# A fused attention and expert layer on eight cores: the four column groups of the value products hold two key tiles times two shares of the queries

## The chip, the cores and the metric

The kernel runs on all 8 cores of one Trainium2 chip, each with its own share of the work and no exchange between them. The metric is device time in microseconds (us) of the slowest core. One execution was also profiled, on every core; rows below are from its slowest core, core 2.

## What is computed

The reference normalises `x` (2 sequences of 2048 tokens, 128 features), and adds to `x` an attention of 16 heads of 8 features and a feed-forward layer with 8 experts, of which the two best by the gate count:

```python
xn = _layernorm(x, axis=-1)
q = _split_heads(query @ q_w.T + q_b, h) / scale        # 16 heads of 8
scores = jnp.einsum('bhqd,bhkd->bhqk', q, k)
attn = jax.nn.softmax(scores.astype(jnp.float32), axis=-1)
ctx = jnp.einsum('bhqk,bhkd->bhqd', attn, v)
out = ctx @ out_w.T + out_b
x = x + attention(xn) + ffn(xn)
```

Each core takes 512 queries of one sequence (a quarter) and all 2048 keys of it. The output is 512 x 128 per core.

## The kernel before

After a first part (statistics, projections, the split of queries and keys into three bf16 parts, the experts), the attention runs as 128 **steps** `t`, 8 per head `h` (`h, s = divmod(t, STEPS)`), each over two key tiles of 128 keys. The program of each engine is written out by hand, and engines meet by semaphores. In one step TensorE (PE) issues, in this order:

- **max scores** (L835, `max_scores`): two matmuls of 512 columns for a head two ahead, into one of two buffers of `psM`. VectorE (DVE) reduces each buffer to row maxima (L558) and, once per head, joins them (L564).
- **scores** (L891, `scores`): two matmuls of 512 queries, one for each key tile, into a ring of three PSUM banks (five from step `TAIL` = 114 on, when no max scores are left). ScalarE (ACT) takes the exponential of each (L714) into `probs`, a ring of 12 slots. A score waits until its bank was read, so `scores(n)` waits for exponential `n - 3`.
- **products** (L912, `products`): `probs` times values into the bank `psO`. The value weights are only 30 columns wide, so four matmuls stand side by side in four groups of 32 columns of the array and write to four groups of 32 partitions of `psO`. A **block** is two steps' four key tiles, one to a column group; it takes the first 256 queries at step 2u + 3 and the other 256 at step 2u + 4 (`due_at`, `PV_LAG` = 3, `queries`). The inputs are fp32, and each such matmul shows as two rows in the profile.
- **visit** (L851, at `s == VISIT` = 3): turns the cut row maxima of the next head into rows, in the 12 leading partitions of a group of `psO`. ACT reads them out (L679, `read_rows`, between the two exponentials of its step), and POOL sends them by DMA into `qM` (L437).

Two heads (a pair) add into `psO`. After a pair ACT **saves** all of it to SBUF (L703, `save`, 128 x 512), ahead of the exponentials of step `s == PV_LAG` of the next pair's first head; the next pair's first products wait for that (`acc_saved`). POOL then adds the four groups in five operations of 30 x 512 (L421 to L430, `sum_groups`), and SP's queue sends the sums on (L333, L336, `place_heads`). For the last but one pair DVE does the sum (L575 to L583). The last pair is saved in two halves (L722) and multiplied straight with `end_w`, whose four groups of rows hold the same weights (L953, L956).

POOL's program is one queue too: `cut(h)` (L403 to L409), which the visit waits for, stands behind `sum_groups`.

Of the kernel before, what the change touches and what calls it, by code (L numbers as in the profile page):

```python
# [28 lines left out]
P = 128  # L29
D = 128  # L30
# [45 lines left out]
PV_LAG = 3  # L76
NPB = 12
PG = 4
STORES = ((0, 2), (2, H))
# [3 lines left out]
def key_tile(s, half):  # L83
# [9 lines left out]
    "w_end": (("end_w", 2 * D + 2),),  # L93
# [10 lines left out]
def due_at(t):  # L104

    return divmod(t - PV_LAG, 2) if t >= PV_LAG else None

# [17 lines left out]
def program(nc, io):  # L125
    with ExitStack() as ctx:
# [20 lines left out]
        end_w = weight("end_w")  # L147
# [59 lines left out]
        moved_done, sums_step, sums_ready = sem("moved_done"), sem("sums_step"), sem("sums_ready")  # L207
# [21 lines left out]
        queries = [slice(i * TQ // 2, (i + 1) * TQ // 2) for i in range(2)]  # L229
        out_bank = [psM[:, 0, i, :].rearrange("p (j d) -> p j d", j=GT) for i in range(2)]  # L230
# [19 lines left out]
        def group(t, g):  # L250

            return t[32 * g:32 * g + VROWS, :]
# [4 lines left out]
        def _(sp):  # L257
# [68 lines left out]
            def place_heads(p):  # L326

                sp.wait_ge(sums_ready, p + 1)
# [25 lines left out]
        def _(pool):  # L354
# [60 lines left out]
            def sum_groups(p):  # L415

                src, out = acc[p % 2], sums[p % 2]
                pool.wait_ge(acc_saved, p + 1)
                if p >= 1:
                    pool.wait_ge(sums_ready, p)  # L420
                pool.tensor_copy(group(moved[0], 0), group(src, 1)).then_inc(moved_done, 1)  # L421
                pool.tensor_copy(group(moved[1], 2), group(src, 3)).then_inc(moved_done, 1)
                pool.wait_ge(moved_done, 2 * p + 2)
                pool.tensor_tensor(group(moved[0], 0), group(src, 0), group(moved[0], 0), ALU.add).then_inc(sums_step, 1)  # L424
                pool.tensor_tensor(group(moved[1], 0), group(src, 2), group(moved[1], 2), ALU.add).then_inc(sums_step, 1)  # L425
                pool.wait_ge(sums_step, 2 * p + 2)
# [41 lines left out]
        def _(dve):  # L468
# [105 lines left out]
            dve.wait_ge(sums_ready, last)  # L574
            dve.tensor_copy(group(moved[0], 0), group(src, 1)).then_inc(moved_done, 1)  # L575
            dve.tensor_copy(group(moved[1], 2), group(src, 3)).then_inc(moved_done, 1)
            dve.wait_ge(moved_done, 2 * last + 2)
            dve.tensor_tensor(group(moved[0], 0), group(src, 0), group(moved[0], 0), ALU.add).then_inc(sums_step, 1)
            dve.tensor_tensor(group(moved[1], 0), group(src, 2), group(moved[1], 2), ALU.add).then_inc(sums_step, 1)
            dve.wait_ge(sums_step, 2 * last + 2)  # L580
            dve.wait_ge(dens_placed[last % 2], 16 * (last // 2))
            dve.wait_ge(heads_placed[last % 2], 16 * 2 * (last // 2))
            dve.tensor_tensor(out[:], group(moved[0], 0), group(moved[1], 0), ALU.add).then_inc(sums_ready, 1)  # L583
# [27 lines left out]
        def _(act):  # L611
# [86 lines left out]
            def save(p):  # L698

                act.wait_ge(pv_done, (p + 1) * 2 * (KT // PG))  # L700
                if p >= 2:
                    act.wait_ge(sums_ready, p - 1)
# [16 lines left out]
            act.wait_ge(pv_done, PAIRS * 2 * (KT // PG))  # L719
            act.wait_ge(sums_ready, PAIRS - 2)  # L720
            for i in range(2):
                act.copy(acc[(PAIRS - 1) % 2][:, queries[i]], psO[:, queries[i]]).then_inc(last_saved, 1)  # L722
# [8 lines left out]
        def _(pe):  # L731
# [162 lines left out]
            def products(u, qs):  # L894

                h, i = divmod(u, KT // PG)
                pe.wait_ge(exp_done, PG * (u + 1))
                first, last = h % 2 == 0 and i == 0, h % 2 == 1 and i == KT // PG - 1
                if i == 0 and qs.start and h + 1 < H:
                    pe.wait_ge(m_rows_ready, h + 2)  # L900
                if u == 0 and not qs.start:
# [4 lines left out]
                if first and h and not qs.start:  # L906
                    pe.wait_ge(acc_saved, h // 2)
                for g in range(PG):
                    n = PG * u + g
                    s = n // 2 % STEPS  # L910
# [3 lines left out]
                if qs.stop == TQ:  # L914
                    mm.then_inc(pv_done, 1)
# [7 lines left out]
            for t in range(NSTEP):  # L923
# [9 lines left out]
                if due_at(t) is not None:  # L933
                    u, i = due_at(t)
                    products(u, queries[i])
                    if s == VISIT and h + 1 < H:
                        visit(h + 1)
# [9 lines left out]
            for j in range(GT):  # L947
                if j % 2 == 0:
                    pe.wait_ge(last_saved, j // 2 + 1)
                tokens = acc[(PAIRS - 1) % 2][:, j * P:(j + 1) * P]  # L950
                if j >= 2:
                    pe.wait_ge(even_ready, j - 1)
                pe.matmul(even_bank[j], tokens, end_w[:, 0:D + 2], start=True, stop=True).then_inc(even_projected, 1)  # L953
                if j >= 2:
                    pe.wait_ge(odd_ready, j - 1)
                pe.matmul(odd_bank[j], tokens, end_w[:, D + 2:], start=True, stop=True).then_inc(odd_projected, 1)  # L956
# [47 lines left out]
```

## Time and profile before

| | |
|---|---|
| runs, slowest core | 207.53, 207.57 and 207.77 us, median 207.57 |
| the profiled execution | 207.84 us; its span, first to last instruction, on core 2: 205.9 us |
| other cores' spans | 204.6 to 205.8 us |
| granted TensorE clock | 0.995 to 1.000 of full speed (2.4 GHz) on every core |
| PE busy | 191.7 us, 93% |
| DVE busy | 177.2 us, 86% |
| ACT busy | 165.1 us, 80% |
| POOL busy | 85.3 us, 41% |

The profiled execution stands 0.27 us above the median of the three runs; 1.9 us of its time lie outside the span. A matmul's end is modelled, and matmuls overlap, so for PE the distances between starts say more than durations. DVE and ACT instructions overlap their neighbours a little as well.

### The profile page before, as it was taken

How to read it: one execution, taken by the hardware profiler on the slowest of the kernel's cores; microseconds unless marked ns; L12 is line 12 of the kernel's file. 1: busy time of each engine (PE TensorE's matmuls, PEld its weight loads, DVE VectorE, ACT ScalarE, POOL GpSimd, SP SyncE). 2: the span in 40 equal slices, each digit the busy share in tenths (PEclk: the TensorE clock that was granted, in tenths of full speed). 3: DMA queues.
4: the chain of work that ended last, by engine and by line, in shares of the span. 5: the costliest groups of instructions: out<-in, count | busy, mean ns of one | idle time of the engine just before them, and what ended most of it. 6: DMA issues, size and time to landing. Idle time of an engine off the chain costs nothing.

```text
span 205.9 us, 4831 instructions; the slowest of 8 cores (204.6 to 205.9 us)
## 1 busy us (share of the span) xinstructions
PE 191.7 (93%) x1754; PEld 75.1 (36%) x1755; DVE 177.2 (86%) x239; ACT 165.1 (80%) x328; POOL 85.3 (41%) x172
## 2 busy tenths in 40 slices
PE   6998899999899899989998998999899989989992
PEld 6864632345233223223332332333233323322351
DVE  4768579888899999999999999999999999935822
ACT  3187624326999999999999999999999999999952
POOL 1640392376414175219414821762294148212003
PEclk9999999999999999999999999999999999999998
DMA  5853459960050404314140000000000000000001
GB/s 122 172 176 69 105 155 298 272 143 3 4 115 14 105 4 117 84 48 99 35 115 4 0 17 3 1 13 4 0 4 19 0 1 3 16 0 17 5 0 51
DMA packets 12780, 12.43 MB, mean 60 GB/s; under 512 B 2484, under 2 KB 11796, under 8 KB 12756
## 3 DMA queue, kind: packets, MB, share of 16 engines
q1 hardware_dynamic: 11588, 11.88, 22.3%
q8 instruction: 14, 0.23, 0.5%
q0 software_dynamic: 1024, 0.11, 0.4%
q10 hardware_dynamic: 144, 0.13, 0.2%
q14 instruction: 10, 0.08, 0.1%
HBM read 7.16 MB, written 4.19 MB: 55 GB/s over the span
## 4 chain that ended last, share of the span: by engine, by line
PE 67%; DVE 9%; ACT 8%; issue 7%; DMA 3%; SPq 3%; POOL 2%; POOLq 0%; ACTq 0%; DVEq 0%
PE psO L912 25%; PE psM L835 15%; PE psE L891 11%; DVE pmax L558 7%; ACT probs L714 5%; PE psO L776 3%; PE psE L860 3%; ACT x L703 2%; SPq L289 2%; DMA qM<-m_rows 2%; PE psO L867 2%; PE psE L769 2%; DMA kM<-k_slots 1%; PE psO L860 1%; PE psM L759 1%
## 5 line engine op out<-in xcount | busy, mean ns | idle before, releaser
L558 DVE TENSOR_REDUCE pmax<-psM 128x1 f32<-128x1024 f32 x128 | 148.3, 1218 | 5.8 <-PE psM L835 4.9
L714 ACT ACTIVATE probs<-psE 128x512 f32<-128x512 f32 x244 | 130.8, 599 | 4.8 <-PE psE L891 1.9
L912 PE MATMUL psO<-probs,v_aug 128*30 128x256 f32 (+1 forms) x1016 | 81.2, 392 | 4.8 <-ACT x L703 4.6
L891 PE MATMUL psE<-qM,kM 51*128 51x512 bf16 x244 | 50.7, 379 | 1.2 <-ACT probs L714 1.1
L835 PE MATMUL psM<-kM,qM 48*128 48x512 bf16 x256 | 49.9, 386 | 1.5 <-DMA kM<-k_slots 1.3
L437 POOL DMA_DIRECT2D qM<-m_rows x32 | 18.0, 565 | 44.3 <-ACT m_rows L679 44.1
L912 PEld LDWEIGHTS psO<-probs,v_aug 128*30 128x30 f32 x1016 | 19.9, 106 | 39.8 <-issue 26.1
L835 PEld LDWEIGHTS psM<-kM,qM 48*128 48x128 bf16 x256 | 12.3, 92 | 53.2 <-issue 29.3
L891 PEld LDWEIGHTS psE<-qM,kM 51*128 51x128 bf16 x244 | 21.3, 94 | 15.0 <-ACT probs L714 8.3
L403 POOL CAST m_parts<-rowmax 128x4 bf16<-128x4 f32 x16 | 2.9, 183 | 29.1 <-DVE rowmax L564 26.2
L686 ACT ACTIVATE hs<-psE,w_ffn 128x512 f32<-128x512 f32 x6 | 4.0, 686 | 7.7 <-PE psE L860 4.7
L776 PE MATMUL psO<-ident 128*128 128x128 f32 x36 | 6.7, 373 | 1.6 <-POOL ident L359 1.6
L430 POOL TENSOR_TENSOR sums<-x 30x512 f32<-30x512 f32 x6 | 7.7, 1290 | 0.5
L424 POOL TENSOR_TENSOR x<-x 30x512 f32<-30x512 f32 x6 | 7.6, 1260 | 0.5
L465 POOL TENSOR_TENSOR xn<-xn 128x128 f32<-128x128 f32 x4 | 1.8, 452 | 14.4 <-ACT xn L726 14.4
L425 POOL TENSOR_TENSOR x<-x 30x512 f32<-30x512 f32 x6 | 7.6, 1261 | 0.4
L413 POOL TENSOR_TENSOR hT<-hs 128x512 f32<-128x512 f32 x4 | 5.1, 1270 | 5.8 <-ACT hs L686 5.7
L776 PEld LDWEIGHTS psO<-ident 128*128 128x128 f32 x36 | 6.5, 285 | 1.6 <-POOL ident L359 1.6
L714 ACT ACTIVATE probs<-psM 128x512 f32<-128x512 f32 x12 | 6.8, 635 | 0.0
L860 PE MATMUL psE<-amT,w_ffn 128*128 128x512 f32 x12 | 6.8, 644 | 0.0
L382 POOL TENSOR_TENSOR am<-ga,mask 128x512 f32<-128x512 f32 x2 | 2.1, 1057 | 10.2 <-DVE mask L541 6.9
L679 ACT CAST m_rows<-psO 12x128 bf16<-12x128 f32 x15 | 3.8, 256 | 3.0 <-PE psO L851 2.9
(124 smaller groups left out, 159.0 us busy)
## 6 DMA issues: line engine op xcount, KB each, us to landing
kM<-k_slots SPq DMA_DIRECT2D x32, 96.0 KB, 2.7
qM<-q_slots SPq DMA_DIRECT2D x16, 96.0 KB, 2.7
k_slots<-parts SPq DMA_DIRECT2D x4, 336.0 KB, 3.7
x<-in_x SPq DMA_DIRECT2D x4, 256.0 KB, 5.2
k_slots<-parts SPq DMA_DIRECT2D x4, 224.0 KB, 3.7
w_ffn<-in_w_ffn SPq DMA_DIRECT2D x1, 834.0 KB, 9.6
qM<-m_rows POOLq DMA_DIRECT2D x32, 3.0 KB, 1.7
k_slots<-parts SPq DMA_DIRECT2D x4, 112.0 KB, 4.1
```

The costliest lines, as they stand in the source:

```text
L413: pool.tensor_tensor(hT[:, f, :], hs[f % 2][0][:], hs[f % 2][1][:], ALU.add).then_inc(h_ready, 1)
L424: pool.tensor_tensor(group(moved[0], 0), group(src, 0), group(moved[0], 0), ALU.add).then_inc(sums_step, 1)
L425: pool.tensor_tensor(group(moved[1], 0), group(src, 2), group(moved[1], 2), ALU.add).then_inc(sums_step, 1)
L430: pool.tensor_tensor(out[:], group(moved[0], 0), group(moved[1], 0), ALU.add).then_inc(sums_ready, 1)
L437: pool.dma_start(qM[r:r + NPART, h, :].rearrange("n (t q) -> n t q", q=P), m_rows[h % 2][:]).then_inc(rows_loaded[h % 2], 16)
L558: dve.tensor_reduce(pmax[:, h % 2, qt, c:c + 1], psM[:, m % 2, :, :], AX.XY, ALU.max).then_inc(m_done, 1)
L714: act.activation(probs[:, n % NPB, :], ring(n), ACT.Exp).then_inc(exp_done, 1)
L776: pe.matmul(dst[:, 0:P], ident[:], ident[:], start=True, stop=True)
L835: mm = pe.matmul(psM[:, m % 2, half, :], qM[rows, h, qt * P:(qt + 1) * P], kM[rows, h, c * G:(c + 1) * G], start=True, stop=True)
L860: pe.matmul(z_bank(f), lora_b[:, f * P:(f + 1) * P], amT[s][:], start=False, stop=(s == 1), skip_group_check=True).then_inc(z_ready, 1)
L891: pe.matmul(ring(n), kM[rows, h, s * P:(s + 1) * P], qM[rows, h, :], start=True, stop=True).then_inc(scores_ready, 1)
L912: mm = pe.matmul(psO[32 * g:32 * g + VROWS, qs], v_aug[:, key_tile(s, n % 2), h // 2, w0:w0 + VROWS], probs[:, n % NPB, qs], start=first a ...
```

## The change

A block becomes one step's two key tiles, and the four column groups hold two key tiles times two shares of the queries (`NQ` = 2): group `2 * half + q` takes key tile `half` and share `q`. A share is not a half of the row but every other stretch of 128 queries (`share`: 0 to 127 and 256 to 383, or 128 to 255 and 384 to 511), so the moving operand is read in two stretches. All of a pair's sums lie in 256 columns of `psO`.

```diff
-PV_LAG = 3
+PV_LAG = 2
+NQ = 2
+HQ = TQ // NQ
-    return divmod(t - PV_LAG, 2) if t >= PV_LAG else None
+    return range(t - PV_LAG if t > PV_LAG + 1 else 0, t - PV_LAG + 1) if t > PV_LAG else ()
+        def share(t, q):
+            return t.rearrange("p (a b c) -> p b a c", a=GT // NQ, b=NQ)[:, q]
+        tiled = lambda t: t.rearrange("p (a c) -> p a c", a=GT // NQ)
...
-                pool.tensor_copy(group(moved[0], 0), group(src, 1)).then_inc(moved_done, 1)
-                pool.tensor_copy(group(moved[1], 2), group(src, 3)).then_inc(moved_done, 1)
-                pool.tensor_tensor(group(moved[0], 0), group(src, 0), group(moved[0], 0), ALU.add).then_inc(sums_step, 1)
-                pool.tensor_tensor(group(moved[1], 0), group(src, 2), group(moved[1], 2), ALU.add).then_inc(sums_step, 1)
-                pool.tensor_tensor(out[:], group(moved[0], 0), group(moved[1], 0), ALU.add).then_inc(sums_ready, 1)
+                for q in range(NQ):
+                    pool.tensor_copy(group(moved[q], q), group(src, NQ + q)).then_inc(moved_done, 1)
+                for q in range(NQ):
+                    pool.wait_ge(moved_done, NQ * p + q + 1)
+                    pool.tensor_tensor(share(out[:], q), group(src, q), group(moved[q], q), ALU.add).then_inc(sums_ready, 1)
...
-                act.copy(acc[p % 2], psO[:]).then_inc(acc_saved, 1)
+                act.copy(acc[p % 2][:, 0:HQ], psO[:, 0:HQ]).then_inc(acc_saved, 1)
...
-                        act.wait_ge(pv_done, (n - NPB) // PG + 1)
+                        act.wait_ge(pv_done, (n - NPB) // 2 + 1)
...
-            for i in range(2):
-                act.copy(acc[(PAIRS - 1) % 2][:, queries[i]], psO[:, queries[i]]).then_inc(last_saved, 1)
+            for i in range(GT // NQ):
+                act.copy(acc[(PAIRS - 1) % 2][:, i * P:(i + 1) * P], psO[:, i * P:(i + 1) * P]).then_inc(last_saved, 1)
...
-                pe.wait_ge(exp_done, PG * (u + 1))
+                pe.wait_ge(exp_done, 2 * (u + 1))
-                if i == 0 and qs.start and h + 1 < H:
+                if s == VISIT - PV_LAG + 1 and h + 1 < H:
                     pe.wait_ge(m_rows_ready, h + 2)
-                    mm = pe.matmul(psO[32 * g:32 * g + VROWS, qs], v_aug[:, key_tile(s, n % 2), h // 2, w0:w0 + VROWS],
-                                   probs[:, n % NPB, qs], start=first and not qs.start, stop=last, skip_group_check=True)
+                    mm = pe.matmul(tiled(psO[32 * g:32 * g + VROWS, 0:HQ]), v_aug[:, key_tile(s, half), h // 2, w0:w0 + VROWS],
+                                   share(probs[:, (2 * u + half) % NPB, :], q), start=first, stop=last, skip_group_check=True)
...
-            products(NSTEP // 2 - 2, queries[1])
+            products(NSTEP - 2)
-            products(NSTEP // 2 - 1, slice(0, TQ))
+            products(NSTEP - 1)
```

DVE's sum of the last but one pair changes as POOL's does. `end_w` doubles to 260 columns per share (zeros where a group of rows belongs to the other share), and the four token tiles at the end use two saved tiles, each with both shares' weights.

On PE, where products begin (step 3), before; L912 is the products, L851 the visit, L835 the max scores, L891 the scores:

```order
L905 MATMUL psO<-ones_bf,zeros_bf 128x512 [waits y_read,ones_set,v_zeroed,exp_done]
L912 MATMUL psO<-probs,v_aug 30x256 x4
L851 MATMUL psO<-ident_bf,m_parts 12x128 [waits consts,cut_ready]
L835 MATMUL psM<-kM,qM 128x512 [waits m_done,k_loaded1_1]
L835 MATMUL psM<-kM,qM 128x512
L891 MATMUL psE<-qM,kM 128x512 [waits exp_done] x2
L912 MATMUL psO<-probs,v_aug 30x256 [waits m_rows_ready,exp_done]
```

and with the change (L917, L857, L841 and L897 in its numbering):

```order
L911 MATMUL psO<-ones_bf,zeros_bf 128x512 [waits y_read,ones_set,v_zeroed,exp_done]
L917 MATMUL psO<-probs,v_aug 30x256 x4
L917 MATMUL psO<-probs,v_aug 30x256 [waits exp_done]
L917 MATMUL psO<-probs,v_aug 30x256 x3
L857 MATMUL psO<-ident_bf,m_parts 12x128 [waits consts,cut_ready]
L841 MATMUL psM<-kM,qM 128x512 [waits m_done,k_loaded1_1]
L841 MATMUL psM<-kM,qM 128x512
```

Two blocks stand at step 3 in place of half a block of four key tiles; from step 4 on each step has four products, as before.

On PE at the end, from the second products behind the last step's scores (L921 and L776 are the projection of the other pairs and a warm-up matmul), before:

```order
L912 MATMUL psO<-probs,v_aug 30x256 [waits exp_done]
L912 MATMUL psO<-probs,v_aug 30x256 x3
L921 MATMUL psM<-w_ffn,rest 128x128 [waits ctxA_ready]
L776 MATMUL psM<-ident 128x128
L912 MATMUL psO<-probs,v_aug 30x512 [waits exp_done]
L912 MATMUL psO<-probs,v_aug 30x512 x3
```

and with the change:

```order
L917 MATMUL psO<-probs,v_aug 30x256 [waits exp_done]
L917 MATMUL psO<-probs,v_aug 30x256 x3
L925 MATMUL psM<-w_ffn,rest 128x128 [waits ctxA_ready]
L782 MATMUL psM<-ident 128x128
L917 MATMUL psO<-probs,v_aug 30x256 [waits exp_done]
L917 MATMUL psO<-probs,v_aug 30x256 x3
```

The last block has half the columns.

On ACT between the visits of the second and of the third head (L714 the exponentials, L703 the save, L679 the reading of the rows), before:

```order
L679 CAST m_rows0<-psO 12x128 [waits rows_loaded0,visited]
L714 ACTIVATE probs<-psE 128x512 [waits pv_done,scores_ready] x15
L703 COPY x<-psO 128x512 [waits pv_done]
L714 ACTIVATE probs<-psE 128x512 [waits pv_done,scores_ready]
L679 CAST m_rows1<-psO 12x128 [waits rows_loaded1,visited]
```

and with the change (L720, L709, L685):

```order
L685 CAST m_rows0<-psO 12x128 [waits rows_loaded0,visited]
L720 ACTIVATE probs<-psE 128x512 [waits pv_done,scores_ready] x13
L709 COPY x<-psO 128x256 [waits pv_done]
L720 ACTIVATE probs<-psE 128x512 [waits pv_done,scores_ready] x3
L685 CAST m_rows1<-psO 12x128 [waits rows_loaded1,visited]
```

The save is half as long and stands two exponentials, one step, earlier, while the reading of the rows stays where it was.

## Rows read from the trace of the kernel before

**Rows 1.** Timeline of DVE, 91 to 125 us: start us, us, engine, line, operation, tiles [idle before].

```profile
91.83 4.64 DVE L558 TENSOR_REDUCE pmax<-psM 128x1 f32<-128x1024 f32 x4 [0.27 <-PE psM L835]
...
96.58 9.14 DVE L558 TENSOR_REDUCE pmax<-psM 128x1 f32<-128x1024 f32 x8
...
105.83 9.38 DVE L558 TENSOR_REDUCE pmax<-psM 128x1 f32<-128x1024 f32 x8
...
115.33 9.14 DVE L558 TENSOR_REDUCE pmax<-psM 128x1 f32<-128x1024 f32 x8
```

**Rows 2.** Timeline of PE, 88.6 to 93.8 us, around one save.

```profile
88.69 0.38 PE L891 MATMUL psE<-qM,kM 51*128 51x512 bf16 x2
89.00 0.64 PE L912 MATMUL psO<-probs,v_aug 128*30 128x256 f32 x8
...
89.80 0.38 PE L891 MATMUL psE<-qM,kM 51*128 51x512 bf16 x2
90.81 0.64 PE L912 MATMUL psO<-probs,v_aug 128*30 128x256 f32 x8 [0.64 <-ACT x L703]
...
91.39 0.39 PE L835 MATMUL psM<-kM,qM 48*128 48x512 bf16 x2
...
93.11 0.64 PE L912 MATMUL psO<-probs,v_aug 128*30 128x256 f32 x8
```

**Rows 3.** Timeline of ACT in the same stretch, 88 to 93.3 us.

```profile
90.08 0.59 ACT L703 COPY x<-psO 128x512 f32<-128x512 f32 x1
...
91.52 0.26 ACT L679 CAST m_rows<-psO 12x128 bf16<-12x128 f32 x1 [0.34 <-PE psO L851]
```

**Rows 4.** Timeline of PE, 79.3 to 84.8 us: visit in a head without a save.

```profile
80.69 0.38 PE L891 MATMUL psE<-qM,kM 51*128 51x512 bf16 x2
...
81.47 0.22 PE L851 MATMUL psO<-ident_bf,m_parts 128*12 128x128 bf16 x1
...
83.47 0.64 PE L912 MATMUL psO<-probs,v_aug 128*30 128x256 f32 x8
```

**Rows 5.** Timeline of PE, 196.2 to 200 us: the end.

```profile
196.32 1.07 PE L912 MATMUL psO<-probs,v_aug 128*30 128x256 f32 x16
...
197.96 1.06 PE L912 MATMUL psO<-probs,v_aug 128*30 128x512 f32 x8
198.96 0.49 PE L921 MATMUL psM<-w_ffn,rest 128*128 128x128 f32 x2
...
199.61 0.46 PE L953 MATMUL psE<-w_end,x 128*128 128x130 f32 x2
```

**Rows 6.** Groups by line and form, ACT: copies of 256 columns out of PSUM.

```profile
L722 ACT COPY x<-psO 128x256 f32<-128x256 f32 x2 | 0.6, 374 | 1.5 <-PE psO L912 1.5
```

**Rows 7.** Timeline of PE, 75 to 78.9 us: a head's first scores.

```profile
77.36 0.39 PE L891 MATMUL psE<-qM,kM 51*128 51x512 bf16 x2 [0.17 <-DMA qM<-m_rows]
```

**Rows 8.** Timeline of DVE, 50 to 55.5 us: where products begin.

```profile
54.00 2.36 DVE L558 TENSOR_REDUCE pmax<-psM 128x1 f32<-128x1024 f32 x2 [0.73 <-PE psM L835]
```

**Rows 9.** Timeline of ACT, 183 to 199.9 us.

```profile
183.71 0.59 ACT L703 COPY x<-psO 128x512 f32<-128x512 f32 x1
...
185.15 0.26 ACT L679 CAST m_rows<-psO 12x128 bf16<-12x128 f32 x1 [0.35 <-PE psO L851]
185.31 1.06 ACT L714 ACTIVATE probs<-psE 128x512 f32<-128x512 f32 x2
...
196.92 0.66 ACT L714 ACTIVATE probs<-psE 128x512 f32<-128x512 f32 x1
199.09 0.65 ACT L722 COPY x<-psO 128x256 f32<-128x256 f32 x2 [1.52 <-PE psO L912]
```

**Rows 10.** Timeline of PE, 192.9 to 194.5 us.

```profile
193.24 0.39 PE L891 MATMUL psE<-qM,kM 51*128 51x512 bf16 x2
193.71 0.64 PE L912 MATMUL psO<-probs,v_aug 128*30 128x256 f32 x8
```

**Rows 11.** Timeline of POOL, 77 to 82 us.

```profile
79.39 0.18 POOL L403 CAST m_parts<-rowmax 128x4 bf16<-128x4 f32 x1
```

More of the change, by code:

```diff
@@ L92 @@
     "w_ffn": (("wi", F), ("lora_B", F), ("wo", FC * D), ("bi", FC), ("out_w", D)),
-    "w_end": (("end_w", 2 * D + 2),),
+    "w_end": (("end_w", NQ * (2 * D + 2)),),
     "w_rows": (("gate_b", E), ("bo", D), ("out_b", D)),
@@ L146, in program @@
         wi, lora_b, bi, out_w = (weight(n) for n in ("wi", "lora_B", "bi", "out_w"))
-        end_w = weight("end_w")
+        end_w = weight("end_w").rearrange("p (q c) -> p q c", q=NQ)
         wo = weight("wo").rearrange("p (f d) -> p f d", f=FC)
@@ L250, in group @@
         def group(t, g):
-            return t[32 * g:32 * g + VROWS, :]
+            return tiled(t[32 * g:32 * g + VROWS, 0:HQ])
         block = ctx.enter_context(nc.Block())
@@ L326, in place_heads @@
             def place_heads(p):
-                sp.wait_ge(sums_ready, p + 1)
+                sp.wait_ge(sums_ready, NQ * (p + 1))
                 if p == PAIRS - 2:
@@ L573, in _ @@
             dve.wait_ge(acc_saved, last + 1)
[L574 to L580, printed above, removed]
+            dve.wait_ge(sums_ready, NQ * last)
+            for q in range(NQ):
+                dve.tensor_copy(group(moved[q], q), group(src, NQ + q)).then_inc(moved_done, 1)
             dve.wait_ge(dens_placed[last % 2], 16 * (last // 2))
             dve.wait_ge(heads_placed[last % 2], 16 * 2 * (last // 2))
-            dve.tensor_tensor(out[:], group(moved[0], 0), group(moved[1], 0), ALU.add).then_inc(sums_ready, 1)
+            for q in range(NQ):
+                dve.wait_ge(moved_done, NQ * last + q + 1)
+                dve.tensor_tensor(share(out[:], q), group(src, q), group(moved[q], q), ALU.add).then_inc(sums_ready, 1)
             for i in range(2):
@@ L892, in scores, with products @@
                           start=True, stop=True).then_inc(scores_ready, 1)
-            def products(u, qs):
-                h, i = divmod(u, KT // PG)
-                pe.wait_ge(exp_done, PG * (u + 1))
-                first, last = h % 2 == 0 and i == 0, h % 2 == 1 and i == KT // PG - 1
-                if i == 0 and qs.start and h + 1 < H:
+            def products(u):
+                h, s = divmod(u, STEPS)
+                pe.wait_ge(exp_done, 2 * (u + 1))
+                first, last = h % 2 == 0 and s == 0, h % 2 == 1 and s == STEPS - 1
+                if s == VISIT - PV_LAG + 1 and h + 1 < H:
                     pe.wait_ge(m_rows_ready, h + 2)
-                if u == 0 and not qs.start:
+                if u == 0:
                     pe.wait_ge(v_zeroed, 2)
@@ L905, in products @@
                     pe.matmul(psO[:], zeros_bf[:], ones_bf[:, 0:TQ], start=True, stop=True)
-                if first and h and not qs.start:
+                if first and h:
                     pe.wait_ge(acc_saved, h // 2)
                 for g in range(PG):
-                    n = PG * u + g
-                    s = n // 2 % STEPS
+                    half, q = divmod(g, NQ)
                     w0 = VODD * (h % 2)
-                    mm = pe.matmul(psO[32 * g:32 * g + VROWS, qs], v_aug[:, key_tile(s, n % 2), h // 2, w0:w0 + VROWS],
-                                   probs[:, n % NPB, qs], start=first and not qs.start, stop=last, skip_group_check=True)
-                if qs.stop == TQ:
-                    mm.then_inc(pv_done, 1)
+                    mm = pe.matmul(tiled(psO[32 * g:32 * g + VROWS, 0:HQ]), v_aug[:, key_tile(s, half), h // 2, w0:w0 + VROWS],
+                                   share(probs[:, (2 * u + half) % NPB, :], q), start=first, stop=last, skip_group_check=True)
+                mm.then_inc(pv_done, 1)
             def project_pairs(a, b):
@@ L932, in _ @@
                     second(FC - 1)
[L933 to L937, printed above, removed]
+                for u in due_at(t):
+                    products(u)
+                if s == VISIT and h + 1 < H:
+                    visit(h + 1)
                 if t in A_AT:
                     project_pairs(*A_AT[t])
-            products(NSTEP // 2 - 2, queries[1])
+            products(NSTEP - 2)
             project_pairs(2, 3)
             warm(psM[:, 0, 1, :], 1)
-            products(NSTEP // 2 - 1, slice(0, TQ))
+            products(NSTEP - 1)
             project_pairs(3, GT)
@@ L978 @@
     }
-    end_w = np.zeros((PG, 32, 2 * D + 2), np.float32)
+    end_w = np.zeros((PG // NQ, NQ, 32, NQ, 2 * D + 2), np.float32)
     for e in range(2):
         r, at = V0 + VW * e, e * (D + 2)
-        end_w[:, r:r + DH, at:at + D] = t(L0_attn_out_w)[D - 2 * DH + e * DH:][:DH]
-        end_w[:, r + DH, D + e] = 1.0
-    weights["end_w"] = end_w.reshape(P, 2 * D + 2)
+        for q in range(NQ):
+            end_w[:, q, r:r + DH, q, at:at + D] = t(L0_attn_out_w)[D - 2 * DH + e * DH:][:DH]
+            end_w[:, q, r + DH, q, D + e] = 1.0
+    weights["end_w"] = end_w.reshape(P, NQ * (2 * D + 2))
     lay = {name: c(np.concatenate([weights[n] for n, _ in parts_of], axis=-1)) for name, parts_of in PACKS.items()}
```

25 lines of the change are left out of this document (12 added, 13 removed).

## The prediction

> **What bounds the kernel now.** I read the busy shares first: PE 93%, DVE 86%, ACT 80%, with TensorE's clock granted at 0.995 or more throughout, so the clock is not in question. Then the timelines, engine by engine, over one pair of heads. In the long middle part (about 60 to 181 us) DVE's heads start at 96.58, 105.83 and 115.33 [rows 1]: 9.25 us, then 9.50 us, 18.75 us for a pair. A head without a wait is 9.25, so DVE alone would need 18.50 a pair; 0.25 is lost, and 0.27 of it shows as a gap that ends with PE's max scores.
>
> PE is what makes that gap. Its steps start 1.11 us apart (scores at 88.69 and 89.80), and the products follow the scores by 0.31 [rows 2]. Sixteen steps are 17.76 us. At the pair's end the products wait for ACT's save and start 1.01 after the scores (89.80 to 90.81), held for 0.70. From the scores of that step to the products two steps later it is 3.31 (89.80 to 93.11), where 2 x 1.11 + 0.31 = 2.53 would do: 0.78 lost for save and visit together. The save itself starts 0.28 after those scores, takes 0.59, and the products start 0.14 behind it; ACT then stands idle for 0.34 before it reads the visit's rows [rows 3]. In a head with a visit and no save the same distance is 2.78 (80.69 to 83.47) [rows 4]: 0.25 lost, because ACT, busy there, reads the rows between two exponentials, and a later score waits for one of these. PE's pair: 17.76 + 0.78 + 0.25 = 18.79, against 18.75 seen. So PE and the waits that meet on it bound the pair, and DVE is only 0.25 behind.
>
> **The change, part by part.**
>
> *Work of PE.* The number of product matmuls, their columns and their weight loads stay as they are, four of 256 columns in each step. I take them at the same time. The one new thing is that the moving operand comes in two stretches of 128. The nearest rows speak for no cost: two blocks of 256 columns take 1.07 and one of 512 takes 1.06 [rows 5], so cutting a stream into two instructions costs 0.01 per block. The other end is 0.09 a step: of a step's 1.11 the products have 0.58 (90.81 to 91.39) and the scores 0.31 [rows 2], which leaves 0.22 for the max scores, as long a stream as the scores; the 0.09 between these two is what PE pays for going over to another kind of matmul, and a broken stream should not cost more. I take nothing, since the 0.01 is the nearer case. The Trainium skill (Advanced Engine Details and Errata, section Memory Cachelines) says that any non-contiguous access pattern in PSUM significantly slows down matmuls. Here the output stays one stretch and only the SBUF operand is broken; by that sentence read widely the change loses, and that is a rival below.
>
> *Six saves in the middle.* A copy of 256 columns takes 0.374 on ACT [rows 6] against 0.59. The products would start 0.28 + 0.37 + 0.14 = 0.79 after the scores, held for 0.48 in place of 0.70. But the visit now comes one step after the save, when ACT is as busy as in a head without a save, so it costs its 0.25 [rows 4], which was nearly hidden behind the hold before (0.78 - 0.70 = 0.08). New loss: 0.48 + 0.25 = 0.73 against 0.78. That is **-0.05** a save, **-0.30** for six. The ends: no gain but the visit's new delay, +0.17 a save; or DVE's floor, -0.25 a save.
>
> *The first pair* also waits for the visit's rows: the first scores of a head wait for a DMA [rows 7], 0.17 idle. Since the rows leave up to 0.22 earlier beside the steps, I take **-0.10** here (0 to -0.17).
>
> *The start.* Step 3 now has two blocks. PE bounds there: DVE waits 0.73 for it [rows 8]. Sixteen product matmuls of the profile (two blocks) take 1.07 in place of 0.64 for eight [rows 5, 2]: **+0.43**, all of it on the path.
>
> *The end.* Last products: 512 columns take until 198.96, 1.00 after their start; a block of 256 has the next matmul 0.58 after its start [rows 2]. **-0.42**, if the last exponential does not hold them: it ends at 196.92 + 0.66 = 197.58, and they start at 197.96 [rows 5, 9]. The save of the last pair goes from 256 to 128 columns; between 512 and 256 columns it fell by 0.22, so another 0.11, but PE's projection and warm-up stand in front of the final matmuls at 199.61 anyway [rows 5]: **-0.03** (0 to -0.11).
>
> *The save in the tail.* After it ACT has no gap: 24 exponentials from 185.31 to 196.92, 0.48 each [rows 9]. Before, the save at 183.71 led to the exponential at 185.31. With the change it stands two exponentials of 0.48 earlier, at 182.74: products at 182.74 + 0.37 + 0.14 = 183.25, next scores 0.58 later at 183.83, products 184.14, rows read 0.71 behind these (90.81 to 91.52, [rows 2, 3]) at 184.85, exponential 0.16 later at 185.01. That is 0.30 less; where ACT is busy the exponential comes somewhat later, so I take **-0.20** (-0.10 to -0.30). PE has only 0.16 of room here (193.24 to 193.71 is 0.47 in place of 0.31 [rows 10]), so ACT passes it on.
>
> *Costed at nothing.* POOL's sum falls from five operations on 512 columns to four on 256, and `cut` no longer stands behind 5 us of it. It begins at 79.39 and the visit it feeds at 81.47 [rows 11, 4], so POOL was early enough already. DVE's own sum and SP's sending of the sums come earlier and nobody waits for them. Every step's products now wait for the second exponential of two steps before, in place of every other step's; its scores have waited for a later exponential already while the ring has three banks. In the tail, with five, this can hold PE but not ACT, which has four exponentials in hand. The larger `end_w` loads behind the loads that matter.
>
> Sum: +0.43 - 0.30 - 0.10 - 0.42 - 0.03 - 0.20 = **-0.62 us**, from the profiled 207.84 to 207.22, or from the median of 207.57, which is 0.27 lower, to **206.9** (206.95).
>
> **Rivals.** What a measurement of this kernel can tell from no change is 0.2%, 0.42 us.
>
> *A. DVE's floor is reached* (13%). If the visit's delay stays hidden as it was, PE's loss per pair is 0.48 + 0.08 + 0.25, its pair 18.57, and DVE's 18.50 takes over: -0.25 six times is -1.5 in place of -0.40: 205.9. For it: DVE is close behind. Against it: nothing holds PE back at the visit any more, so ACT will be busy.
>
> *B. Broken reads cost* (8%). If each product matmul loses a little where its stream jumps, the price is paid in all 128 steps. 0.01 a step [rows 5] is 1.3 us, 0.02 is 2.6 us and gives 209.5; from 0.008 a step the change is slower by over 0.2%. Against it: 1.07 beside 1.06. It ends slower.
>
> *C. The end gives nothing back* (15%). If the last products are held by the last exponential or by PE's own drain, the start's 0.43 stays: -0.62 + 0.45 = -0.17, 207.4. For it: only 0.38 lie between that exponential's end and the products. Against it: both move together.
>
> *D. The hold stays and the visit is added* (10%). If the products after a save wait as long as before, by ACT reaching the save later, while the visit costs its 0.25 in a step of its own, each pair is 0.17 longer: +1.0 in place of -0.30, so 208.2. It decides from a copy that saves under 0.1 us of hold. It ends slower too.
>
> **How the numbers follow.** The forecast has 54%, with 206.5 to 207.4 as its own range from the ends of its terms; some 37 of the 54 lie below 207.15. Faster by over 0.2%: 0.37 + 0.13 (A) = 0.50. Within: 0.17 + 0.15 (C) = 0.32. Slower: 0.08 + 0.10 = 0.18. The range of 205.8 to 208.3 takes in A's and D's values and leaves out B and the outer parts of A and D.
>
> **What would show it.** Right: product blocks still 0.64 long and steps 1.11 apart; products 0.79 behind the scores at a save; 2.78 around every visit; a pair of heads near 18.70; step 3 longer by 0.43; last products 0.57 long in place of 1.00; exponentials without a gap after the save in the tail. Wrong: product rows longer than 0.64 (B), a pair at 18.50 with PE waiting for DVE (A), the last block starting later relative to the last exponential (C), or products still 1.0 behind the scores at a save (D).

## The result and the profile after

The changed kernel took 206.38 us in the median of four runs (205.99 to 206.90), the kernel before 207.55 beside it: ratio 0.9943, 95% interval 0.9919 to 0.9967, so -1.17 us, with -0.7 and -1.7 as its bounds. The forecast was 206.9, a gain of 0.62. A second measurement, in the last series below, gave ratio 0.9921 (0.9908 to 0.9935), -1.7 us. The sign and the wide range held. The gain is about twice what was forecast, nearly three times in the second measurement, and both times (206.38 and 206.16) lie just below the 206.5 to 207.4 that the ends of the forecast's terms gave, between the forecast and rival A's 205.9.

The profiled execution of the changed kernel (206.9 us, span 205.1 on core 4) again shows the clock at 0.995 to 1.000 on every core. PE is busy for 192.7 us, DVE for 175.2, ACT for 163.9, POOL for 68.9 (85.3 before). The slowest core began its products 0.7 us later than core 2, and that start differs from core to core and from run to run. So I compare core 2 with core 2, and means over the eight cores.

The timeline of PE in the changed kernel, core 2, around one save (the answer to [rows 2]); L897 are scores, L917 products, L857 the visit:

```profile
88.52 0.38 PE L897 MATMUL psE<-qM,kM 51*128 51x512 bf16 x2
89.32 0.64 PE L917 MATMUL psO<-probs,v_aug 128*30 128x256 f32 x8 [0.42 <-ACT x L709]
89.89 0.39 PE L841 MATMUL psM<-kM,qM 48*128 48x512 bf16 x2
90.12 0.38 PE L897 MATMUL psE<-qM,kM 51*128 51x512 bf16 x2
90.43 0.64 PE L917 MATMUL psO<-probs,v_aug 128*30 128x256 f32 x8
90.88 0.22 PE L857 MATMUL psO<-ident_bf,m_parts 128*12 128x128 bf16 x1
...
92.76 0.64 PE L917 MATMUL psO<-probs,v_aug 128*30 128x256 f32 x8
```

And the visit in a head without a save (the answer to [rows 4]):

```profile
99.09 0.38 PE L897 MATMUL psE<-qM,kM 51*128 51x512 bf16 x2
...
99.86 0.22 PE L857 MATMUL psO<-ident_bf,m_parts 128*12 128x128 bf16 x1
...
101.88 0.42 PE L917 MATMUL psO<-probs,v_aug 128*30 128x256 f32 x4
```

The products stand 0.80 behind the scores at the save (88.52 to 89.32), where 1.01 was before and 0.79 was forecast. The first product block after it is 0.64 long, as before. Over the visit, from the scores at 90.12 to the products two steps later at 92.76, it is 2.64, where 2.53 would do: 0.11 lost, not the 0.25 that the forecast took. In the other head it is still 2.79 (99.09 to 101.88), so 0.26 lost.

ACT in the same stretch (L709 is the save, L685 reads the visit's rows):

```profile
88.80 0.38 ACT L709 COPY x<-psO 128x256 f32<-128x256 f32 x1
89.05 1.12 ACT L720 ACTIVATE probs<-psE 128x512 f32<-128x512 f32 x2
90.53 0.60 ACT L720 ACTIVATE probs<-psE 128x512 f32<-128x512 f32 x1 [0.36 <-PE psE L897]
91.17 0.25 ACT L685 CAST m_rows<-psO 12x128 bf16<-12x128 f32 x1
91.33 8.77 ACT L720 ACTIVATE probs<-psE 128x512 f32<-128x512 f32 x16
100.14 0.26 ACT L685 CAST m_rows<-psO 12x128 bf16<-12x128 f32 x1
100.42 2.06 ACT L720 ACTIVATE probs<-psE 128x512 f32<-128x512 f32 x4
```

The copy is 0.38 long, as forecast. The two reads of rows are equally long, but the next exponential starts 0.16 behind the first (91.17 to 91.33) and 0.28 behind the second (100.14 to 100.42). Put against the ends: in the first case it starts 0.09 before the read ends, in the second 0.02 after. It isn't kept waiting by PE there: PE had started the scores that it takes at 99.09. This small difference is what the experiments follow up.

Where the time went, as distances between scores of given steps, means over the eight cores (a pair is 16 steps):

| stretch | before | after | difference | forecast |
|---|---|---|---|---|
| steps 0 to 8 (the start) | 10.27 | 10.73 | +0.46 | +0.43 |
| first pair, steps 8 to 24 | 18.86 | 18.59 | -0.27 | -0.15 |
| pairs two and three, each | 18.75 | 18.58 | -0.17 | -0.05 |
| pair four | 19.02 | 18.62 | -0.40 | -0.05 |
| pair five | 18.75 | 18.66 | -0.09 | -0.05 |
| pair six | 18.76 | 18.59 | -0.17 | -0.05 |
| steps 104 to 120 (the save in the tail) | 17.57 | 17.35 | -0.22 | -0.20 |
| step 120 to the last save | 10.22 | 9.81 | -0.41 | -0.42 |
| last save to the end | 6.84 | 6.74 | -0.10 | -0.03 |
| sum | 157.80 | 156.25 | -1.54 | -0.62 |

The ends of the kernel came as forecast; the six pairs in the middle gave 1.27 in place of 0.40. DVE still waits now and then, so it isn't the bound. Its timeline, core 2 (the answer to [rows 1]):

```profile
86.90 9.21 DVE L566 TENSOR_REDUCE pmax<-psM 128x1 f32<-128x1024 f32 x8
...
96.23 9.14 DVE L566 TENSOR_REDUCE pmax<-psM 128x1 f32<-128x1024 f32 x8
...
105.48 9.22 DVE L566 TENSOR_REDUCE pmax<-psM 128x1 f32<-128x1024 f32 x8
...
124.44 9.14 DVE L566 TENSOR_REDUCE pmax<-psM 128x1 f32<-128x1024 f32 x8 [0.29 <-DVE rowmax L572]
```

A pair is 18.58 (86.90 to 105.48); its first head (9.21) holds short waits, its second (9.14) none. The last row shows a break of 0.29 with nothing of another engine before it. The trace of before has the same break in pair four, core 2:

```profile
124.95 9.28 DVE L558 TENSOR_REDUCE pmax<-psM 128x1 f32<-128x1024 f32 x8 [0.28 <-DVE rowmax L564]
```

There PE took it over nearly in full (19.02); now it costs 0.04 in pair four and 0.07 in pair five. Net, that is 0.15 of gain that the forecast had not looked at. The steps of core 2 say where it goes. In the changed kernel DVE's break makes the step just before the save 1.37 long in place of 1.11, and the products then stand only 0.53 behind the scores at the save, not 0.80: the hold and the break overlap. Before, the long step (1.38) stands two steps ahead of the save, and the products there are still 0.99 behind. What makes the break is not shown.

### The profile page after: what moved, and what is told of

Read it like the earlier page. It is cut to its first block, busy times and chain, and to the rows that moved or that the text cites. A ratio compares the mean times of both kernels' runs of the same rounds, so it can differ in the third digit from the quotient of the medians.

```text
span 205.1 us, 4841 instructions; the slowest of 8 cores (201.9 to 205.1 us)
## 1 busy us (share of the span) xinstructions
PE 192.7 (94%) x1763; PEld 75.4 (37%) x1763; DVE 175.2 (85%) x238; ACT 163.9 (80%) x328; POOL 68.9 (34%) x166
## 4 chain that ended last, share of the span: by engine, by line
PE 76%; DMA 7%; issue 5%; ACT 4%; SPq 3%; DVE 2%; POOL 2%; POOLq 0%; ACTq 0%; DVEq 0%
PE psO L917 32%; PE psM L841 18%; PE psE L897 13%; DMA x<-in_x 4%; PE psE L866 3%; SPq L298 2%; PE psO L873 2%; ACT probs L720 2%; PE psE L775 2%; DMA qM<-m_rows 1%; DMA kM<-k_slots 1%; ACT x L709 1%; PE psO L866 1%; POOL qM L445 1%; PE psM L925 1%
## 5 line engine op out<-in xcount | busy, mean ns | idle before, releaser
L720 ACT ACTIVATE probs<-psE 128x512 f32<-128x512 f32 x244 | 130.6, 599 | 6.4 <-PE psE L897 3.3
L917 PE MATMUL psO<-probs,v_aug 128*30 128x256 f32 x1024 | 81.2, 390 | 2.8 <-ACT x L709 2.7
L897 PE MATMUL psE<-qM,kM 51*128 51x512 bf16 x244 | 50.8, 379 | 1.6 <-ACT probs L720 1.1
L841 PE MATMUL psM<-kM,qM 48*128 48x512 bf16 x256 | 49.9, 386 | 0.8 <-DMA kM<-k_slots 0.6
L917 PEld LDWEIGHTS psO<-probs,v_aug 128*30 128x30 f32 x1024 | 20.2, 106 | 38.5 <-issue 23.3
L841 PEld LDWEIGHTS psM<-kM,qM 48*128 48x128 bf16 x256 | 12.3, 92 | 52.7 <-DVE pmax L566 29.6
L897 PEld LDWEIGHTS psE<-qM,kM 51*128 51x128 bf16 x244 | 21.4, 94 | 14.8 <-ACT probs L720 7.7
L437 POOL TENSOR_TENSOR sums<-x 30x256 f32<-30x256 f32 x12 | 8.7, 728 | 0.9
L493 DVE BATCH_NORM_STATS2 stats<-x 128x6 f32<-128x128 f32 x16 | 3.5, 280 | 5.4 <-DMA x<-in_x 5.4
L624 ACT COPY xnT<-psE 128x512 f32<-128x512 f32 x4 | 2.3, 585 | 6.4 <-PE psE L747 6.4
L720 ACT ACTIVATE probs<-psM 128x512 f32<-128x512 f32 x12 | 6.8, 628 | 0.1
L606 DVE TENSOR_TENSOR xn<-psM,y_tok 128x384 f32<-128x384 f32 (+1 forms) x2 | 0.8, 425 | 6.4 <-PE psM L925 6.4
L594 DVE RECIPROCAL rest<-rest 128x256 f32<-128x256 f32 x2 | 3.5, 1750 | 2.4 <-DMA rest<-sums 2.4
```

The costliest lines, as they stand in the source:

```text
L437: pool.tensor_tensor(share(out[:], q), group(src, q), group(moved[q], q), ALU.add).then_inc(sums_ready, 1)
L841: mm = pe.matmul(psM[:, m % 2, half, :], qM[rows, h, qt * P:(qt + 1) * P], kM[rows, h, c * G:(c + 1) * G], start=True, stop=True)
L897: pe.matmul(ring(n), kM[rows, h, s * P:(s + 1) * P], qM[rows, h, :], start=True, stop=True).then_inc(scores_ready, 1)
L917: mm = pe.matmul(tiled(psO[32 * g:32 * g + VROWS, 0:HQ]), v_aug[:, key_tile(s, half), h // 2, w0:w0 + VROWS], share(probs[:, (2 * u + half ...
```

## The experiments

All edits are to the changed kernel. The question was why the visit after a save costs 0.11 and the other 0.26. Two theories: it depends on *what ACT and PE are doing* there (a save has just passed), or on *the place of the rows*. `rows_at` puts the rows of odd heads, whose visits fall into the head before them, into partitions 0 to 11 of the sums' bank, and those of even heads into partitions 32 to 43. The visit behind a save is always of the first kind. In the figures below, "over the visit" is the distance of the 2.64 and 2.79 above.

**The two places exchanged.**

```
-            g = (h - 1) % 2
+            g = h % 2
```

> The changed kernel with one edit: the visit's rows of odd heads go to the second column group (partitions 32 to 43 of psO) and those of even heads to the first (partitions 0 to 11). Place theory: the exponential behind the reading of the rows starts 0.28 us after it where the rows are read from partitions 32 to 43 and 0.16 where they are read from 0 to 11, so now the step behind a save shows 0.28 and a loss of 0.25 for its visit, the other head of the pair 0.16 and 0.08; a pair of heads stays at 18.59. State theory: ACT was left idle by the save, so the visit behind a save stays cheap (0.16, loss 0.08) and the other stays at 0.28.

One run, 206.27 us. The costs changed places: 2.78 over the visit after the save, 2.64 over the other. ACT in this kernel:

```profile
91.12 0.26 ACT L685 CAST m_rows<-psO 12x128 bf16<-12x128 f32 x1
91.40 8.80 ACT L720 ACTIVATE probs<-psE 128x512 f32<-128x512 f32 x16
100.24 0.26 ACT L685 CAST m_rows<-psO 12x128 bf16<-12x128 f32 x1
100.40 2.05 ACT L720 ACTIVATE probs<-psE 128x512 f32<-128x512 f32 x4
```

Now 0.28 stands behind the first read and 0.16 behind the second. The pair stays at 18.59, since the sum of the two is the same. That the save has just passed is ruled out as the cause; the place goes with the cost.

**The rows written to the partitions they are read from**, so that the copy does not shift them from 32 to 0. `rows_out` is that place, in a `m_rows` of 64 partitions, and the DMA reads from there.

```
-                act.copy(m_rows[h % 2][:], rows_at(h) if h else z_bank(1)[0:V0, 0:P]).then_inc(m_rows_ready, 1)
+                act.copy(rows_out(h), rows_at(h) if h else z_bank(1)[0:V0, 0:P]).then_inc(m_rows_ready, 1)
```

> The changed kernel, with the rows of a visit that stand in partitions 32 to 43 of psO also written to partitions 32 to 43 of m_rows instead of 0 to 11. Place theory, if what costs is the shift between partitions: 0.16 us instead of 0.28 between reading and next exponential in every head, the visit's loss falls from 0.25 to 0.08 in one head of the pair, a pair from 18.59 to 18.50 where DVE takes over, six times 0.09 and a little in the tail: 0.5 to 0.7 us faster than the changed kernel, about 205.8. Place theory, if the partition that is read costs, shifted or not: no change. State theory: no change (18.59, 206.4).

206.2 us, ratio 0.9933 (0.9909 to 0.9958); 2.64 and 2.78, pair 18.59: nothing changed. The shift on the way out is not the cause.

**The save at its old length.** It copies all 512 columns of the bank, 256 of them unused.

```
-                act.copy(acc[p % 2][:, 0:HQ], psO[:, 0:HQ]).then_inc(acc_saved, 1)
+                act.copy(acc[p % 2], psO[:]).then_inc(acc_saved, 1)
```

> The changed kernel, but each of the seven saves copies all 512 columns again (the second half holds nothing that is used). If the length of the save is what shortened the hold: products 1.01 us behind the scores at a save instead of 0.80, a pair 18.59 + 0.21 = 18.80, seven times 0.21 is 1.5 us slower than the changed kernel: 207.9. If the gain came from the save's place one step ahead of the visit, or from POOL's shorter sum: the pair stays within 0.05 of 18.59 and the time at 206.4 to 206.8.

207.77 us, ratio 0.9998 (0.9983 to 1.0013): the whole gain is gone. PE around the save:

```profile
88.08 0.38 PE L897 MATMUL psE<-qM,kM 51*128 51x512 bf16 x2
89.10 0.64 PE L917 MATMUL psO<-probs,v_aug 128*30 128x256 f32 x8 [0.64 <-ACT x L709]
```

The products stand 1.02 behind the scores again, and the pair is 18.80 in the mean of all six. This splits the -0.17 of a pair: the rest of the change costs 0.05 (18.75 to 18.80), of which 0.03 is the visit's 0.11 in place of 0.08, and the shorter copy gives 0.21 (18.80 to 18.59), nearly all of the 0.22 by which the hold fell. Here pair four takes 18.80 too: the break of DVE costs nothing, with the copy as long as before. So what absorbs it is not the shorter copy.

**The products three steps behind.** The last two key tiles are then a block at the end again, step 3 has one block, and save and visit share a step as before.

```
-PV_LAG = 2
+PV_LAG = 3
...
-    return range(t - PV_LAG if t > PV_LAG + 1 else 0, t - PV_LAG + 1) if t > PV_LAG else ()
+    return range(t - PV_LAG, t - PV_LAG + 1) if t >= PV_LAG else ()
...
+            products(NSTEP - 3)
```

> The changed kernel with PV_LAG = 3: the column groups as in the change, but products stand three steps behind the scores, so save and visit are in one step again, step 3 has one block and the end has one block more. The forecast's reckoning (a visit in a step of its own costs 0.25, behind a save 0.08): a pair is 0.17 shorter than with the visit in a step of its own. Place theory: what the visit costs hangs on its head alone, 0.08 in both, so a pair stays at 18.59. For the ends both say: from the first products to the first save 0.43 less beside the one step that the save stands later, and 0.43 more at the end, so the time within 0.2 us of the changed kernel's 206.4.

206.4 us, ratio 0.9933 (0.9910 to 0.9957). The start is 10.30 (10.73 with lag 2), and from the last exponential to the last save it takes 2.18 in place of 1.75: +0.43 and -0.43 cancel, as the forecast had them. A pair without the break is 18.57, so in such a pair it is worth nothing whether the save and the visit share a step. Pair four is another matter: it takes 18.83 in place of 18.62, with pair five at 18.57 in place of 18.66. The long step stands two ahead of the save again, the products at the save are 0.78 behind, and the break costs its 0.26. Absorbing it, 0.15 of the gain, thus comes from the lag of two steps. From the first scores to the end this kernel takes 156.50 in the mean over the cores (156.25 with lag 2), a difference too small to be told in the time.

**Unbroken reads.** Each share of the queries is one half of the 512, so a product matmul reads 256 columns in one stretch. `tiled` and the four token tiles at the end follow.

```
-            return t.rearrange("p (a b c) -> p b a c", a=GT // NQ, b=NQ)[:, q]
+            return t[:, q * HQ:(q + 1) * HQ]
```

> The changed kernel, but the two shares of the queries are the first 256 and the last 256 of the head's 512, so that each product matmul reads one unbroken stretch of 256 columns. If the broken read cost nothing (what I hold now, since the product blocks read 0.64 us for 8 matmuls before and after): the blocks stay at 0.64, the pair of heads at 18.59, the time at 206.4 within 0.3. If each jump in the stream cost something that the trace's modelled ends hide, the steps give it back: 0.01 a step would be 1.3 us, so about 205.1, and pairs near 18.4 to 18.5.

206.1 us, ratio 0.9917 (0.9891 to 0.9942). Plain pairs 18.58, start 10.73, the same as with broken reads; the interval overlaps those of both measurements of the changed kernel. A stream in two stretches of 128 floats costs nothing that the steps show: rival B is out.

**Both visits' rows in partitions 0 to 11**, in the bank's spare columns 256 to 511.

```
-            g = (h - 1) % 2
-            return psO[32 * g:32 * g + V0, 0:P]
+            c = HQ + P * ((h - 1) % 2)
+            return psO[0:V0, c:c + P]
```

> The changed kernel with the rows of both visits in partitions 0 to 11, in the spare columns 256 to 511 of the same bank, in place of partitions 0 to 11 for one head and 32 to 43 for the other. If the place that ACT reads sets when its next exponential starts: 0.16 us behind the read in both kinds of head (0.28 in one of them now), the distance over a visit 2.64 to 2.67 in both (2.78 in one now), PE's loss at it 0.11 in place of 0.25, so the pair 18.59 - 0.14 = 18.45, and DVE's floor of 18.50 takes over: -0.09 a pair, some -0.6 over the run, 205.8. If the place was only a companion of something else in that head (its step's parity, the save): the costs stay at 0.16 and 0.28, pair 18.59, 206.4. If reading other columns of the bank that the products write costs: a longer read than now and 206.6 or more.

205.65 us, ratio 0.9891 (0.9872 to 0.9909). 2.64 over both visits. DVE in this kernel, core 2:

```profile
95.01 9.14 DVE L566 TENSOR_REDUCE pmax<-psM 128x1 f32<-128x1024 f32 x8
104.19 0.16 DVE L572 TENSOR_REDUCE rowmax<-pmax 128x4 f32<-128x8 f32 x1
104.27 9.14 DVE L566 TENSOR_REDUCE pmax<-psM 128x1 f32<-128x1024 f32 x8
113.44 0.16 DVE L572 TENSOR_REDUCE rowmax<-pmax 128x4 f32<-128x8 f32 x1
113.52 4.62 DVE L566 TENSOR_REDUCE pmax<-psM 128x1 f32<-128x1024 f32 x4
```

9.26 and 9.25 from head to head, no wait in any head of the middle but the break at 123: the floor of 18.50 that the forecast worked out as rival A, reached here and not by the change itself. PE's first three pairs are even 18.44, near the 17.76 + 0.49 + 0.11 + 0.11 = 18.47 of its measured prices; then DVE holds it.

**Both in partitions 32 to 43**, in the same spare columns.

```
-            return psO[0:V0, c:c + P]
+            return psO[32:32 + V0, c:c + P]
```

> The kernel with the visits' rows in the spare columns, but in partitions 32 to 43 for both kinds of head, the counterpart of the one with partitions 0 to 11 for both. If the partitions that ACT reads from set the price: the next exponential 0.28 us behind the read in both, 2.78 over both visits, PE's pair 17.71 + 0.48 + 0.25 + 0.25 = 18.7, time 206.7 to 207. If the columns did it (any place outside the sums' columns being cheap): 0.16 in both and a pair of 18.50, 205.7.

207.33 us, ratio 0.9975 (0.9963 to 0.9988), a little above the 206.7 to 207 expected. 2.79 over both visits, pair 18.73. ACT in this kernel, core 2:

```profile
90.81 0.26 ACT L685 CAST m_rows<-psO 12x128 bf16<-12x128 f32 x1
91.09 8.80 ACT L720 ACTIVATE probs<-psE 128x512 f32<-128x512 f32 x16
99.93 0.26 ACT L685 CAST m_rows<-psO 12x128 bf16<-12x128 f32 x1
100.21 2.06 ACT L720 ACTIVATE probs<-psE 128x512 f32<-128x512 f32 x4
```

0.28 behind both reads. Between this kernel and the one before it only the partitions of twelve rows differ, and 1.7 us of time. Columns are ruled out as the cause.

**The first block inside step 3**, between its two score blocks, on top of the spare columns.

```
-    return range(t - PV_LAG if t > PV_LAG + 1 else 0, t - PV_LAG + 1) if t > PV_LAG else ()
+    return range(t - PV_LAG, t - PV_LAG + 1) if t > PV_LAG else ()
...
+                if t == PV_LAG + 1:
+                    products(0)
```

> The kernel with the rows of both visits in the spare columns, and in it the first block of products put between the two score blocks of step 3, so that no step has two blocks. PE stood idle for 0.81 us before the first block of that step, waiting for DVE; a block of 0.43 to 0.57 fits in it. If that idle time is free: the first products come about 0.4 earlier relative to the rest, -0.33 us, so 205.5 where the other edit alone gives 205.8. If the second exponential of step 0 or the bank of the next scores holds the block there, PE loses at the start what it saves later: no difference, 205.8, or slower by up to 0.4.

205.62 us, ratio 0.9881 (0.9859 to 0.9902). The start is 10.58 in place of 10.73, so -0.15 and not -0.33. PE, core 2:

```profile
52.33 0.37 PE L911 MATMUL psO<-ones_bf,zeros_bf 3*128 3x512 bf16 x1 [0.52 <-ACT y L701]
52.63 0.64 PE L917 MATMUL psO<-probs,v_aug 128*30 128x256 f32 x8
53.20 0.39 PE L897 MATMUL psE<-qM,kM 51*128 51x512 bf16 x1
```

The idle time was not free to its end: the sums' bank still holds the expert result until ACT has read it, and 0.52 of the 0.81 stays. The 0.81 itself ends, in the changed kernel's trace, with an exponential of ACT, and not with DVE as was expected. In the time nothing can be told from the kernel without this edit.

**The last head's rows by another queue.** The transfer of that head's rows holds PE in some cores, before the change (five of eight) as after it (four). The changed kernel, core 4, and its tail:

```profile
187.17 0.39 PE L897 MATMUL psM<-qM,kM 51*128 51x512 bf16 x2
187.49 0.64 PE L917 MATMUL psO<-probs,v_aug 128*30 128x256 f32 x8
188.63 0.39 PE L897 MATMUL psE<-qM,kM 51*128 51x512 bf16 x2 [0.50 <-DMA qM<-m_rows]
```

A step there takes 0.89 where nothing holds it; here it is 1.46. In two kernels SP's queue sends these rows, and PE waits for `last_rows` there (the same edit, with the two edits of the kernel above and alone):

```
+                if p == PAIRS - 2:
+                    sp.wait_ge(m_rows_ready, H)
+                    for half in range(2):
...
+                                     m_rows[(H - 1) % 2][:]).then_inc(last_rows, 16)
...
-                send_rows(h)
+                if h < H - 1:
+                    send_rows(h)
```

> As the one before it, but the small rows of the last head are sent by SP's queue in place of POOL's. Before this edit the first scores of the last head wait for that transfer in some cores: the step there takes 1.26 to 1.46 us in place of 0.89 in cores 2, 4 and 5 of the changed kernel. If the wait is the issue on POOL (0.57 us) and its landing: the step takes 0.89 to 1.0 in every core, those cores gain up to 0.3 to 0.5 us, 205.2 in place of 205.5. If the transfer itself is what takes long (2.8 us whoever issues it), or PE's wait is covered by ACT there: no difference in time.

> The changed kernel with one difference: the rows of the last head are sent by SP's queue, not by POOL's. If that wait reaches the end: step 119 to 120 takes 0.89 in all cores, from the first scores to the end 155.8 in all of them (156.1 to 156.7 now), the time 0.4 to 0.6 below the changed kernel on the same chip. If POOL's last output transfers gain from the shorter queue instead, the part from the last save to the end falls by 0.17 as in the kernel with all three edits. If neither: no difference.

With the other edits: 205.05 us, ratio 0.9861 (0.9839 to 0.9883). Alone: 205.66, ratio 0.9903 (0.9889 to 0.9917), 0.50 below the changed kernel in the same series, though the intervals of the two ratios still overlap a little. In both the step takes 0.88 to 0.90 in all eight cores, as here in core 4 of the first:

```profile
184.64 0.39 PE L908 MATMUL psE<-qM,kM 51*128 51x512 bf16 x2
...
185.53 0.39 PE L908 MATMUL psM<-qM,kM 51*128 51x512 bf16 x2
...
186.42 0.39 PE L908 MATMUL psE<-qM,kM 51*128 51x512 bf16 x2
```

From the products' first block to the end it is 150.95 to 151.11 over the cores with this edit alone, where the changed kernel has 151.12 to 151.76. Part of that is not the wait: the last save to the end is 0.16 to 0.17 shorter in every core (6.57 and 6.58 for 6.74); the engines' rows there keep their distances, and the difference lies behind the last transfer's issue. The cause of that part stays open.

**The changed kernel again.**

> The changed kernel once more, unaltered, for two things: a second measure of its gain, and a base on the same chip for the next kernel. The parts that I added up from the median core give -1.7 us from the first scores to the end, the first measurement gave -1.17 with 0.5 either way. If the parts hold in the time: -1.5 to -1.8, ratio 0.992. If a wait that falls on the slowest core eats some of it every time: -1.2, ratio 0.994. In some cores the first scores of the last head should again stand 0.2 to 0.6 late for its rows.

206.16 us, ratio 0.9921 (0.9908 to 0.9935). The mean over cores from the first scores to the end is 156.17 (156.25 the first time, 157.80 before). So the parts, -1.54 and -1.63, agree with both measurements of the time (-0.7 to -1.7, and -1.4 to -1.9). In four cores the last head's rows were late by 0.16 to 0.32.

## Why the prediction was half right

*Work of PE: right.* Blocks of 0.64, steps of 1.11, and unbroken reads change nothing. The Trainium skill (Advanced Engine Details and Errata, section Memory Cachelines) says of PSUM that any non-contiguous access pattern significantly slows down matmuls. The run with unbroken reads shows no such cost for an SBUF operand whose stretches are 128 floats long: plain pairs of 18.58 in both forms.

*The start and the end: right.* +0.46 for +0.43 and -0.51 for -0.45; the run with lag 3 shows the two as one exchange that balances. The last 0.07 is in the step from the last save on, where I took -0.03 of a possible -0.11.

*The save in the tail: right in size,* -0.22 for -0.20; in the cores that do not wait for the last head's rows it is 17.40 and 17.15, so -0.25.

*The six saves: the step that failed.* The term read "the visit now comes one step after the save, when ACT is as busy as in a head without a save, so it costs its 0.25 [rows 4]". The hold fell as forecast (0.80 against 0.79). The visit costs 0.11. I carried a price from one head to the other on the ground that ACT's load would be the same, and it was; but the price hung on the partitions in which the rows stand, and the two heads differ in these. The number was there to be seen in the rows of before: the next exponential starts 0.16 behind the read at 185.15 [rows 9], and that row was used without setting it beside a read in the other kind of head, where it is 0.28:

```profile
81.73 0.26 ACT L679 CAST m_rows<-psO 12x128 bf16<-12x128 f32 x1
82.01 0.60 ACT L714 ACTIVATE probs<-psE 128x512 f32<-128x512 f32 x1
```

These rows alone could not have told the place from the save, since ACT was also idle before the read at 185.15. With the measured prices PE's pair is 17.76 + 0.49 + 0.11 + 0.26 = 18.62 against 18.59 seen. The same sum with the full copy gives 17.76 + 0.71 + 0.11 + 0.26 = 18.84 against 18.80, and with both visits at partitions 32 to 43 it gives 17.76 + 0.49 + 0.26 + 0.26 = 18.77 against 18.73. It is 0.03 to 0.04 high each time, so the differences stand. The term missed 0.12 a pair, 0.7 in all. Two of the prediction's own signs of being right failed with it: 2.78 around every visit (2.64 behind a save) and a pair near 18.70 (18.59).

*The first pair: right.* It gained 0.10 more than the pairs behind it (-0.27 beside -0.17), and the wait of [rows 7] is gone. The size owes something to luck: it was read from core 2, where this pair had lost 0.33 over the others, while three cores had lost nothing.

*Left out:* the break in DVE at pair four, which now mostly overlaps the save's hold because it comes in the step just before it, another 0.15. With the 0.7 this is the 0.87 by which the middle missed.

*The rivals.* A came half true. Its condition was that the visit stays nearly hidden, with PE's pair at 18.57, and 18.59 was measured. Its consequence, DVE's floor, did not come, and by its own sum could not: PE's 18.57 is longer than DVE's 18.50. So its price was -0.18 a pair and not -0.25; the floor came only with the rows moved. B fell with the unbroken reads. C fell: the last products start 1.04 behind the last exponential's start, as before (195.68 to 196.72; 196.92 to 197.96 [rows 5, 9]), and the next matmul follows after 0.57. The end in core 2:

```profile
196.72 0.64 PE L917 MATMUL psO<-probs,v_aug 128*30 128x256 f32 x8
197.29 0.49 PE L925 MATMUL psM<-w_ffn,rest 128*128 128x128 f32 x2
...
197.84 0.46 PE L956 MATMUL psE<-w_end,x 128*128 128x130 f32 x2
```

D fell: at a save the products stand 0.80 behind the scores, and not 1.0.

## What to carry to other kernels

Before a wait's price is carried from one place of a loop to another, lay the rows of both places side by side and ask in what they differ beyond the engine's load; here it was the partitions of a 12-row tile. Where a copy stands on the path of an in-order engine, its length comes back nearly in full (0.21 of 0.22 a pair), while moving it apart from the visit gave nothing in a plain pair. It paid only where DVE's break then fell just ahead of the save: there the break cost 0.11 in place of 0.26, since two holds of PE that meet cost less than their sum. A small transfer in the last stage of an eight-core kernel is judged on the slowest core: in the changed kernel a late one held one core by 0.57 us and four of the eight not at all.

## What the runs showed of the hardware

The read of 12 rows of 128 floats out of PSUM takes 0.25 to 0.26 us on ACT wherever the rows stand, but the exponential behind it starts 0.16 us after the read's start for partitions 0 to 11 and 0.28 us after it for partitions 32 to 43. In the first case it overlaps the read's end by 0.09, in the second it starts 0.02 after the read has ended: an overlap is lost. That held at every visit in every kernel of this study and does not depend on the columns or on the partitions written. What in the engine makes it was not found; the runs only exclude the neighbours in time, the columns and the shift between partitions. Two things they do not tell apart. PE's writing of the rows always moved with ACT's reading. And the exponentials all read from partition 0 on, so it may be the partitions themselves or their change from one instruction to the next that costs.
